# A macaron layer on eight cores: x laid out by partition, and its second half moved up in the load queue

### Which function is being tuned?

```python
x = x + 0.5 * ffn(layernorm(x))      # silu(x gate) * (x up), 704 wide, then down, each with its scales
x = x + attention(layernorm(x))
x = x + 0.5 * ffn(layernorm(x))      # the same feed-forward weights

# attention: 16 heads, query 128 + 64 rotated, latent 64
q_nope, q_pe = split(x @ q_w.T)          # q_pe is turned by rope
kv_lat, k_pe = split(x @ kv_down_w.T)    # k_pe is turned by rope, shared by the heads
kv = layernorm(kv_lat) * g + b
k_nope, v = split(kv @ kv_up_w.T)
out = softmax(q . k / sqrt(192)) v, then @ out_w.T
```

### What was edited?

On the host, x is rearranged so that each of the 128 partitions finds its 8 rows of 256 numbers side by side in memory; before, the 8 rows of a partition lay 128 rows apart. The kernel takes the array as it comes. The load of the other tokens' x (512 KB) is issued before `qp` (1024 KB) and `kvd` (128 KB) instead of behind them.

```diff
-def macaron(nc, x_in, gu_in, dn_in, scales_in, ...
-    x_dram = x_in.rearrange("(t p) d -> p t d", p=P)
+def macaron(nc, x_dram, gu_in, dn_in, scales_in, ...
...
                         sp.dma_start(dn_raw[:, :, :], dn_in).then_inc(ld.dn, 16)
+                sp.dma_start(x[:, CT:, :], x_dram[:, CT:, :]).then_inc(ld.x[2], 16)
                 sp.dma_start(qp_raw[:, :, :, :], qp_in).then_inc(ld.qp, 16)
                 sp.dma_start(kvd_raw[:, :, :], kvd_in).then_inc(ld.kvd, 16)
-                sp.dma_start(x[:, CT:, :], x_dram[:, CT:, :]).then_inc(ld.x[2], 16)
                 sp.dma_start(cs[:, :, :, :], rope_in[:, 0:CT, :, :]).then_inc(ld.cs, 16)
...
-        arrays = {"x": own_first(x[batch], half), **shared, "rope": table, "qrope": turned}
+        arrays = {"x": own_first(x[batch], half).reshape(KT, P, HID).swapaxes(0, 1), **shared, "rope": table, "qrope": turned}
```

More of the change, by code:

```diff
@@ L275, in __init__, with macaron @@
         self.xres = sem("at_xres")
-def macaron(nc, x_in, gu_in, dn_in, scales_in, rows_in, kvd_in, qn_in, qp_in, kvu_in, ow_in, rope_in, qrope_in, out):
-    x_dram = x_in.rearrange("(t p) d -> p t d", p=P)
+def macaron(nc, x_dram, gu_in, dn_in, scales_in, rows_in, kvd_in, qn_in, qp_in, kvu_in, ow_in, rope_in, qrope_in, out):
     out_dram = out.rearrange("(t p) d -> p t d", p=P)
```

### What did one profiled run look like?

How to read it: one execution, slowest core, us unless ns; L and a number is a source line. 1 busy time by engine, 2 the same in 40 slices (tenths; PEclk the granted TensorE clock), 3 DMA queues, 4 the chain that set the end, 5 groups by cost and what they waited for, 6 DMA issues and landing times. The chain is left out here.

```text
span 330.8 us, 5724 instructions; the slowest of 8 cores (329.4 to 330.8 us)
## 1 busy us (share of the span) xinstructions
PE 320.1 (97%) x1896; PEld 257.5 (78%) x1896; DVE 253.8 (77%) x422; ACT 228.1 (69%) x422; POOL 227.3 (69%) x207
## 2 busy tenths in 40 slices
PE   6999999999898999999999999999999999999996
PEld 6876989987666777787787877877778767778896
DVE  3486988788878797787977877879778778875632
ACT  2648533524568898887888888879887898767332
POOL 3573864664479998887887878877888798443433
PEclk9999999999999999999999999999999999999999
DMA  6999200000000000000000000000000000000010
GB/s 166 315 335 322 96 0 4 14 3 0 1 0 2 0 2 1 2 0 16 0 3 1 3 0 0 3 0 0 2 1 2 0 1 2 0 4 0 0 34 32
DMA packets 4748, 11.37 MB, mean 34 GB/s; under 512 B 624, under 2 KB 3568, under 8 KB 4080
## 3 DMA queue, kind: packets, MB, share of 16 engines
q1 hardware_dynamic: 4432, 10.88, 10.5%
q10 hardware_dynamic: 288, 0.14, 0.1%
HBM read 10.43 MB, written 0.52 MB: 33 GB/s over the span
## 5 line engine op out<-in xcount | busy, mean ns | idle before, releaser
L1086 ACT ACTIVATE prob<-s_pair,raise_p 128x512 f32<-128x512 f32 x128 | 87.3, 686 | 30.2 <-PE s_pair L1590 27.1
L851 POOL TENSOR_TENSOR odd_lows<-prob,p_hi 128x512 f16<-128x512 f32 x53 | 73.2, 1396 | 22.0 <-ACT p_hi L1098 18.4
L851 POOL TENSOR_TENSOR even_lows<-prob,p_hi 128x512 f16<-128x512 f32 x53 | 72.5, 1379 | 19.7 <-ACT p_hi L1098 15.3
L1334 DVE TENSOR_REDUCE mx<-pre_bank 128x1 f32<-128x1024 f32 x58 | 70.8, 1220 | 16.9 <-PE pre_bank L1540 16.4
L1098 ACT ACTIVATE p_hi<-prob 128x512 fp32r<-128x512 f32 x120 | 75.4, 628 | 0.0
L1590 PE MATMUL s_pair<-q_hi,kst_lo 128*128 128x512 f32 x128 | 52.1, 407 | 0.0
L1590 PE MATMUL s_pair<-q_hi,kst_hi 128*128 128x512 f32 x128 | 50.2, 392 | 0.0
L1590 PE MATMUL s_pair<-q_lo,kst_hi 128*128 128x512 f32 x128 | 50.0, 391 | 0.0
L1607 PE MATMUL pair<-p_hi,vst 128*128 128x512 f32 x128 | 40.0, 394 | 0.0
L1540 PE MATMUL pre_bank<-kst_hi,q_hi 128*128 128x512 f32 x116 | 37.3, 403 | 1.3 <-DVE mx L1334 0.8
L1540 PEld LDWEIGHTS pre_bank<-kst_hi,q_hi 128*128 128x128 f32 x116 | 20.5, 188 | 11.2 <-issue 6.0
(11 more groups left out here) (243 smaller groups left out, 767.6 us busy)
## 6 DMA issues: line engine op xcount, KB each, us to landing
qn_raw<-in_qn SPq DMA_DIRECT2D x2, 1024.0 KB, 15.3
ow_raw<-in_ow SPq DMA_DIRECT2D x1, 2048.0 KB, 19.8
kvu<-in_kvu SPq DMA_DIRECT2D x1, 1024.0 KB, 10.3
qp_raw<-in_qp SPq DMA_DIRECT2D x1, 1024.0 KB, 20.1
dn_raw<-in_dn SPq DMA_DIRECT2D x1, 768.0 KB, 14.2
x<-in_x SPq DMA_DIRECT2D x2, 256.0 KB, 4.2
gu_raw<-in_gu SPq DMA_DIRECT2D x2, 256.0 KB, 6.1
gu_raw<-in_gu SPq DMA_DIRECT2D x1, 512.0 KB, 7.3
```

Of the source, the lines that this page charges most:

```text
L851: vec.tensor_tensor(p_lo[n % 2][:, kt, :], prob[:, kt % PROB_BUFS, :], f32(p_hi[:, kt % SPLIT_BUFS, :]), ALU.subtract).then_inc(done, 1)
L1086: nc.scalar.activation(prob[:, kt % PROB_BUFS, :], S_BANK[kt % 2], ACT.Exp, bias=raise_p[:, :], scale=SCALE).then_inc(at.e, 1)
L1334: nc.vector.reduce_max(mx[n % 2][:, b:b + 1], maxima_bank(n, b), AX).then_inc(at.mx, 1)
```

### How long did it take before?

| what | before |
|---|---|
| time, median of 2 runs | 332.28 us |
| the profiled execution's own time | 332.59 us |
| its span on the slowest core | 330.8 us (the cores: 329.4 to 330.8) |
| granted TensorE clock, mean of each core | 0.999 to 1.000 |
| TensorE (PE) busy | 320.1 us, 97% of the span, 1896 matmuls |
| VectorE (DVE), ScalarE (ACT), GpSimd (POOL) busy | 77%, 69%, 69% |
| HBM read, written | 10.43 MB, 0.52 MB |

### What was predicted before the run?

TensorE, busy for 97% of the span, was taken to bound the kernel, with time to save only at its head. The sum was 332.28 - 0.65 (second landing) + 0 (reordering) = 331.6 us, expected between 330.7 and 332.6.

### What happened to the run time?

The edit cost 1.4% of the run time.

The changed kernel takes 337.37 us (median of 11 runs, 336.9 to 337.56), the kernel before in the same session 332.36 us. The ratio is 1.0138, with a 95% interval of 1.0113 to 1.0162: the change costs 5.0 us. The profiled execution of the changed kernel took 337.42 us, its span on the slowest core is 335.6 us.

A forecast was written before the change was run, and what follows sets the result against it.

The forecast's parts named there:

- the term drawn from it: At the head, the second piece of x lands about 0.65 us sooner, a third of the 1.99 us between landings.
- a gain near 1.5 us: At the head, the gap between the two landings of x all but vanishes, giving 330.8 us.
- a fixed run of warm-up transposes: At TensorE's head, the only other thing holding the products behind the second piece; no time put on it.
- strongest counter-case: At the head, fewer, longer packets spread worse over transfer engines; second piece 0.5 us later, 332.8 us; no separate chance given.
- The reordering: Moving the other tokens' x load forward brings 0 us, since VectorE takes it up without waiting.
- all three moved transfers: The loads that change places should all be in by about 30.3 us in either order, before their use.
- a shift of the first product: Each microsecond by which the first products start sooner should move everything behind them, as later idle time is small.

### Why was the prediction wrong?

The prediction was 331.6 us, a gain of 0.65; the change costs 5.0 us (337.37 against 332.36 us, ratio 1.0138, interval 1.0113 to 1.0162).

**The main cause.** The new layout puts the starts of the partitions' runs exactly 8 KB apart in memory, and the loads of the own x are then slow. Between 2 and 8 us the slowest core (core 1) moved 122, 77 and 110 GB/s where the slowest core before had 234, 114 and 287, with the transfer engines shown equally busy on average (0.86). With a pitch of 9 KB and nothing else different from the changed kernel the time was 332.2 us (kernel before beside it 332.55), and with each piece laid out as a contiguous block of its own, in runs of 2 KB, 332.02 us (332.61). With the 8 KB pitch but runs of 1 KB, as many for an own piece as before the change, it was 337.54 us. So it is the pitch (the distance from one start to the next), not the length or the number of the runs, and not the spread. The Trainium skill, in "DMA: Bandwidth & Descriptors", section "Latency and other measured facts", has a row on the HBM row pitch at large powers of two: at pitches of 2 MiB and more, copies of [128 partitions x 16 KiB] were slower, and padding a pitch of 4 MiB by 4 KiB gave the full rate back. The runs here look alike at a far smaller size: a pitch of 8 KB is enough, with runs of 2 KB, and 1 KB of padding cures it. No run shows whether it is the same effect.

**The step that failed.** "The new layout turns two runs of 1 KB per partition into one of 2 KB, so the two pieces have half as many packets" is true, and the term drawn from it, 0.65 us off the second landing, has the wrong sign. I counted packets and their length and never asked for the address at which each begins. Between the slowest cores of the two profiles the second piece is taken up at 8.87 us instead of 6.26: +2.61 us. (The slow core of the changed kernel, core 1, was not the slowest before; it took the piece up at 5.39 us then.) The term was right for longer runs at most, and even that is not shown: with contiguous pieces and 2 KB runs the ratio is 0.9959, but its interval (0.9915 to 1.0004) includes no gain at all.

There was also less to win than the forecast allowed. It held a gain near 1.5 us possible if the gap between the two landings all but vanished. But VectorE waited only 0.95 us of those 1.99 us for the second piece; the rest was its work on the first. On six of the eight cores before, it took up the second piece 0.95 to 1.24 us after the first, so it hardly waited there.

**The step that was missing.** The prediction said that the products are otherwise held only by a fixed run of warm-up transposes, and put nothing for TensorE's clock. That holds only while these transposes keep the clock up. On the slow core the 28 transposes ended at 6.7 us and the x came so late that TensorE was idle for 3.85 us; the granted clock fell from 1.00 to 0.50 and stayed there until about 15.8 us. The first product then followed the second piece by 6.75 us instead of 4.76: +1.99 us. A longer warm-up in the changed kernel brought the time to 335.92 us (ratio 1.0072 to the kernel before), and a core that kept its clock by it, with 1.52 us idle, was back at 4.76 us. The two terms sum to 2.61 + 1.99 = 4.60 us, all of the later start of the first product (15.62 against 11.02) and nearly all of the 4.8 us in the spans. The Trainium skill, in "TensorE: Matmul & The Clock Gate", section "HAM oscillation — how this bites in real kernels", tells of waits on DMA between products that throw the engine back to the slow clock; this trace agrees, with 3.85 us idle and four transposes in 1.12 instead of 0.65 us.

**The other side of the forecast.** Its strongest counter-case was a second piece that lands 0.5 us later because fewer, longer packets spread worse, at 332.8 us. The place was right, the reason was refuted by the kernel with contiguous pieces and the same packets (332.02 us), and the size fell short by four fifths of the landing delay and by the whole clock term.

**What held.** The reordering was expected to bring nothing: alone it gave a ratio of 0.9999 (0.9989 to 1.001). That all three moved transfers would be in by about 30.3 us was a little early: the rope part of the query weights landed at 31.2 us with the order alone changed (first read at 35.66) and at 33.2 us in the changed kernel (first read at 40.89). Nobody waited for it. And a shift of the first product does move the whole rest: span less that start is 319.8 to 320.5 us on every core of both profiles.

**Why the time shows it so fully.** The metric takes the slowest of eight cores. In the profile of the changed kernel two cores lost nothing (330.3 and 330.4 us) and core 1 lost 5.7 (335.6 against 329.9 us), 4.8 of them beyond the slowest core of before. Which cores are hit changes from run to run, but in every run at least one had a clock of 0.995 or less. The kernel before met a late core too, but seldom: in 5 of the 19 executions timed beside the layout experiments a single core took 333.7 to 336.4 us while the others stayed at 330.8 or less. No trace shows such an execution, so what delayed that core is not known.

### What carries over to other kernels?

When a host layout is changed so that each partition finds its data side by side, look at where the runs of one load begin, not only at how long they are: a load that takes a part of each partition's block inherits the block's size as its pitch, and here a pitch of exactly 8 KB cost 5.0 us of 332 while 9 KB cost nothing. Lay out each load as its own contiguous block, or pad the block. Where TensorE's clock is kept up by a fixed run of dummy work, a load that comes later than that run is paid twice, once for the wait and once for the clock; check the idle time ahead of the first real work on every core, since one late core sets the time.

### What did the runs show of the hardware?

- 128 runs of 2 KB, 8 KB apart, read at the start by all cores at once: the second piece of 256 KB was taken up between 5.49 and 8.87 us, depending on the core. With 9 KB between them it was between 4.76 and 5.69 us on all eight. That the transfer engines show a busy share of 0.82 to 0.91 while they move 77 to 122 GB/s points to packets that were themselves slow. At which part of the memory they meet, and whether the cores disturb one another there, was not tried.
- Only 8 KB and 9 KB were compared with the piece spread out. In the kernel before the starts within a tile are 1 KB apart and with contiguous pieces 2 KB, both powers of two and both without the loss. So whether 8 KB hurts as a power of two, and from which pitch on, is not shown.
- The pitch was no milder on 1 KB runs: all eight cores were late in that profile (second piece taken up at 7.67 to 9.22 us), where with 2 KB runs four of eight kept a mean clock of 0.999 or more.
- With TensorE idle for 3.85 us ahead of its first transposes of the tokens, the granted clock went from 1.00 to 0.50, and it came back only at about 15.8 us, some 5 us after TensorE had taken up work again at 10.59; 1.99 us of it were lost. In the kernel with 50 warm-up transposes one core kept its clock with 1.52 us idle ahead of its first transposes, and another (core 1, 1.78 us idle) lost it, at a mean of 0.92 between 10 and 12 us and 0.50 between 12 and 14.
